# A six-layer recurrent block with attention ahead of it: first norm by four tiles, masks in pieces, and another order of the loop on every engine

### Which function is being tuned?

```python
xn = _layernorm(x, axis=-1)
s = _L0_attn_ref(xn, ...)            # rmsnorm, q/k/v, l2norm, causal softmax, Wo, xn + gate * out
g = _silu(_L0_ffn_ref(xn, ...))
x = x + s * g

# the six layers of _L0_ffn_ref (HEADS 16, DIM_HEAD 64, WINDOW 32)
for i in range(DEPTH):
    x = attn_layer(shift_tokens(x), Wqkv[i], q_scale[i], k_scale[i], Wo[i]) + x
    x = ffn_layer(shift_tokens(x), ln_g[i], ln_b[i], W1[i], b1[i], W2[i], b2[i]) + x

def attn_layer(x, Wqkv, qs, ksc, Wo):
    q, k, v = heads of x @ Wqkv
    q = l2norm(q) * qs; k = l2norm(k) * ksc
    q = q * cos * scale + rotate_half(q) * sin * scale        # k with 1 / scale
    # each window of 32 queries sees its own 32 keys and the 32 before it
    mask = (it < jb) | (it > jb + w) | (jb == -1)
    sim = where(mask, -finfo.max, einsum(q, k) * QK_SCALE)
    out = einsum(softmax(sim), v)
    return out @ Wo

def ffn_layer(x, g, bln, W1, b1, W2, b2):
    xn = (x - mean) / sqrt(var + 1e-05) * g + bln
    a, gate = split(xn @ W1 + b1)
    return a * gelu(gate) @ W2 + b2
```

### Which lines change?

- First phase: x is loaded, normalised and turned by four tiles in place of eight, and the second mean square comes from the variance on POOL, in place of eight squarings on ScalarE (ACT). The DMAs of the identity and the q, k, v weights go ahead of the other constants. The first squares are taken on DVE, the keys are normalised and split ahead of the queries, and the first chunk's second projection has a PSUM area of its own.
- Loop start: pair 0 is copied into `xin` ahead of the rotary table of layer 0, and that table is made in two parts (both are still waited for by the first rotary product).
- Masks: eight products of 64 x 32 by 512 columns write the mask, one for each quarter of the rows and each bank, in place of two of 128 x 128; ACT makes a copy of the edge mask once per pair.
- `weights` runs on POOL alone, four a step; DVE has none.
- All five engines have another order in the loop; POOL and PE run a step further ahead.

Left out of the diff below: removed lines of the order lists of DVE, PE and ACT (they stand in the code above), and the renumbered semaphores that follow the new order.

```diff
     inside = (j >= q) & (j <= q + WIN)
-    first = inside & ((j >= WIN) | (np.arange(P)[:, None] >= WIN))
...
+        def projected(g, n):
+
+            return even[:, 0:BANK] if (g, n) == (0, 1) else aside
...
+                def load_x(g):
+                    at = g * CT % BT * P
+                    sp.dma_start(g_x[:, CT * g:CT * g + CT, :],
+                                 x[row_of(g), at:at + CT * P, :].rearrange("(t p) d -> p t d", p=P)).then_inc(s_x[g], 16)
+
+                load_x(0)
+                sp.dma_start(ident[:, :], c_ident).then_inc(s_id, 16)
+                sp.dma_start(nwc[:, :], norm_w.rearrange("(p a) -> p a", a=1)).then_inc(s_id, 16)
+                sp.dma_start(wg[:, 0:GH * GD], Wq).then_inc(s_gw, 16)
+                sp.dma_start(wg[:, GH * GD:GQK * GD], Wk).then_inc(s_gw, 16)
+                sp.dma_start(wg[:, GQK * GD:GQKV], Wv).then_inc(s_gw, 16)
+                load_x(1)
+                for dst, src in ((tmp_causal, c_causal), (tmp_band, c_band), (keep[:, :], c_keep)):
+                    sp.dma_start(dst, src).then_inc(s_const, 16)
+                sp.dma_start(ltc[:, :], log_t.unsqueeze(0).to_broadcast([P, 1])).then_inc(s_const, 16)
+                sp.dma_start(gatec[:, :], gate.unsqueeze(0).to_broadcast([P, 1])).then_inc(s_const, 16)
+                sp.dma_start(lng[:, :], ln_g).then_inc(s_const, 16)
+                sp.dma_start(lnb[:, :], ln_b).then_inc(s_const, 16)
+                sp.dma_start(wog, Wo_g).then_inc(s_gw, 16)
+                load_x(2)
+                load_x(3)
                 sp.dma_start(rot[:, :, :, :], c_rot).then_inc(s_wl, 16)
                 for n, s in enumerate((q_scale, k_scale)):
                     sp.dma_start(qks[:, :, 2 * n, :],
...
-                def row_norms(r):
-                    pool.wait_ge(a_mv, r + 1)
-                    pool.tensor_tensor(out=g_var[:, :], in0=g_mv[:, :, 1], in1=eps_ln[:, :], op=ALU.add).then_inc(a_ve, 1)
-                    pool.wait_ge(a_ve, r + 1)
-                    pool.tensor_tensor(out=g_rstd[:, :], in0=g_var[:, :], in1=minus_half[:, 0:BT],
+                def norms_of(g):
+
+                    of = slice(CT * (g % 2), CT * (g % 2) + CT)
+                    var, rstd_g, ms = g_mv[:, of, 1], g_rstd[:, of], g_ms[:, of]
+                    pool.wait_ge(a_mv, g + 1)
+                    pool.tensor_tensor(out=g_var[:, of], in0=var, in1=eps_ln[:, 0:CT], op=ALU.add).then_inc(a_ve, 1)
+                    pool.wait_ge(a_ve, g + 1)
+                    pool.tensor_tensor(out=rstd_g, in0=g_var[:, of], in1=minus_half[:, 0:CT],
                                        op=ALU.pow).then_inc(a_rstd, 1)
-                    pool.wait_ge(a_ms, r + 1)
-                    pool.tensor_tensor(out=g_ms[:, :], in0=g_ms[:, :], in1=eps_rms[:, :], op=ALU.add).then_inc(a_rmsv, 1)
-                    pool.wait_ge(a_rmsv, r + 1)
-                    pool.tensor_tensor(out=g_rms[:, :], in0=g_ms[:, :], in1=minus_half[:, 0:BT],
+                    pool.wait_ge(a_rstd, g + 1)
+                    pool.tensor_tensor(out=ms, in0=var, in1=rstd_g, op=ALU.mult).then_inc(a_ms, 1)
+                    pool.wait_ge(a_ms, 3 * g + 1)
+                    pool.tensor_tensor(out=ms, in0=ms, in1=rstd_g, op=ALU.mult).then_inc(a_ms, 1)
+                    pool.wait_ge(a_ms, 3 * g + 2)
+                    pool.tensor_tensor(out=ms, in0=ms, in1=eps_rms[:, 0:CT], op=ALU.add).then_inc(a_ms, 1)
+                    pool.wait_ge(a_ms, 3 * g + 3)
+                    pool.tensor_tensor(out=g_rms[:, of], in0=ms, in1=minus_half[:, 0:CT],
                                        op=ALU.pow).then_inc(a_rms, 1)
...
+                def squared(g):
                     pool.wait_ge(a_p, 2 * g + 2)
...
+                def lengths(g):
...
-                chunk(0)
-                row_norms(1)
+                norms_of(0)
+                norms_of(1)
+                lengths(0)
                 for g in range(1, CHUNKS):
-                    chunk(g)
+                    squared(g)
+                    if g + 1 < CHUNKS:
+                        norms_of(g + 1)
+                    lengths(g)
                 pool.memset(xsT[:, :], 0.0)
...
-                def mean_squares(r):
-                    act.wait_ge(a_xn, r + 1)
-                    if r:
-                        act.wait_ge(a_rms, r)
-                    for t in range(BT):
-                        ins = act.activation(s_all[:, BT * r + t, :], x_all[:, BT * r + t, :], ACT.Square, scale=DIM ** -0.5,
-                                             accum_out=g_ms[:, t:t + 1])
-                    ins.then_inc(a_ms, 1)
...
-                    act.wait_ge(a_n, g + 1)
-                    act.activation(q4r[:, :, 0:2, :], g_nq.unsqueeze(2).to_broadcast([P, CT * GH, 2, GD]), ACT.Copy)
+                    act.wait_ge(a_n, 2 * g + 1)
                     act.activation(k4r[:, :, 0::2, :], g_nk.unsqueeze(2).to_broadcast([P, CT * GKV, 2, GD]), ACT.Copy
+                                   ).then_inc(a_hi, 1)
+                    act.wait_ge(a_n, 2 * g + 2)
+                    act.activation(q4r[:, :, 0:2, :], g_nq.unsqueeze(2).to_broadcast([P, CT * GH, 2, GD]), ACT.Copy
                                    ).then_inc(a_hi, 1)
...
                         act.wait_ge(a_o, T - 1)
                     act.activation(g_rT[:, T % 2, :], odd[:, DIM:2 * DIM], ACT.Copy).then_inc(a_oT, 1)
+                act.wait_ge(s_id, 16 * N_ID)
...
+                def first_squares():
+                    dve.wait_ge(a_p, 2)
+                    dve.tensor_tensor(out=g_sq, in0=g_p, in1=g_p, op=ALU.mult).then_inc(a_sq, 1)
...
                 def qkv(g, n):
-                    if n:
+                    if n == 0:
+                        pe.wait_ge(a_hT, g + 1)
+                    elif g:
                         pe.wait_ge(a_p, 2 * g + 1)
-                    else:
-                        pe.wait_ge(a_hT, g + 1)
                     for t in range(2):
-                        mm = pe.matmul(aside[:, t * GQKV:(t + 1) * GQKV], g_hT[:, (2 * n + t) * P:(2 * n + t + 1) * P], wg,
+                        mm = pe.matmul(projected(g, n)[:, t * GQKV:(t + 1) * GQKV], g_hT[:, (2 * n + t) * P:(2 * n + t + 1) * P], wg,
                                        start=True, stop=True)
                     mm.then_inc(a_qkv, 1)
...
                 def gather(p):
+                    if zero(p):
+                        return
                     pool.wait_ge(x_new, p + 1)
                     after(pool, xT_done, p)
                     pool.tensor_copy(xin[:, :, :], x_all[:, bass.ds(p % PAIRS * 2, 2), :]).then_inc(xin_ready, 1)
                     pool.tensor_tensor(out=pr, in0=pr, in1=rtotal[:, b, HP * g:HP * g + HP].unsqueeze(2)
                                        .to_broadcast([P, HP, KEYS]), op=ALU.mult).then_inc(P_norm[g], 1)
-                pool.tensor_tensor(out=rot_l[:, 0, :, :, :], in0=rot[:, :, :, :],
-                                   in1=qks[:, 0, :, :].unsqueeze(2).to_broadcast([P, 4, BT, HD]),
-                                   op=ALU.mult).then_inc(tab_ready, BT)
+                pool.wait_ge(x_new, 1)
+                pool.tensor_copy(xin[:, :, :], x_all[:, 0:2, :]).then_inc(xin_ready, 1)
+                for lo, hi in ((0, 2), (2, BT)):
+                    pool.tensor_tensor(out=rot_l[:, 0, :, lo:hi, :], in0=rot[:, :, lo:hi, :],
+                                       in1=qks[:, 0, :, :].unsqueeze(2).to_broadcast([P, 4, hi - lo, HD]),
+                                       op=ALU.mult).then_inc(tab_ready, hi - lo)
                 def body(i):
-                    if on(i):
-                        variance(i)
-                        deviation(i)
                     if on(i + 1):
-                        weights(i + 1, 1, 0)
-                    if on(i + 2):
-                        norms(i + 2, 0, 1)
-                        norms(i + 2, 1, 0)
-                        add(i + 2, 1, 0)
-                        norms(i + 2, 1, 1)
-                        add(i + 2, 1, 1)
-                    if on(i + 4):
-                        gather(i + 4)
-                    if on(i + 2):
-                        weights(i + 2, 0, 0)
+                        variance(i + 1)
+                        deviation(i + 1)
+                        add_bias(i + 1)
                     if on(i + 3):
                         add(i + 3, 0, 0)
                         add(i + 3, 0, 1)
-                    if on(i + 4):
-                        table(i + 4)
-                    if on(i + 3):
+                    if on(i + 2):
+                        weights(i + 2, 1, 0)
+                        weights(i + 2, 1, 1)
+                    if on(i + 3):
+                        norms(i + 3, 0, 1)
                         norms(i + 3, 0, 0)
-                    if on(i + 1):
-                        add_bias(i + 1)
-
-                steps(pool, 4, body)
+                        norms(i + 3, 1, 1)
```

(242 more changed lines are left out.)

232 lines of the change are left out of this document (41 added, 191 removed).

### What did one profiled run look like?

The page is one execution under the profiler, slowest core; times in us unless marked ns, Lnnn a source line. Parts: engine busy times, 40 slices in busy tenths (PEclk is TensorE's granted clock), DMA queues, the critical chain, the costliest instruction groups (busy, mean ns, idle before and its releaser), DMA issues. The chain is left out here.

```text
span 1840.0 us, 77662 instructions
## 1 busy us (share of the span) xinstructions
PE 1703.0 (93%) x32320; PEld 1245.9 (68%) x32320; DVE 1596.0 (87%) x2673; ACT 1238.1 (67%) x1912; POOL 1322.2 (72%) x845
## 2 busy tenths in 40 slices
PE   2788679899999999999999999999999999999985
PEld 1566356677777777777777777777777777777764
DVE  3688588899999999999999999999999999999982
ACT  2577356677767777776767767777677776777753
POOL 2111667778878788887878878788787887878860
PEclk9899799999999999999999999999999999999996
DMA  4000121221222222122221222212222121221211
GB/s 131 1 2 1 26 60 45 60 66 51 60 66 58 66 54 63 52 69 63 58 60 42 76 65 58 60 49 62 71 58 61 52 70 52 60 54 46 59 40 48
DMA packets 90279, 101.08 MB, mean 55 GB/s; under 512 B 33394, under 2 KB 48368, under 8 KB 89968
## 3 DMA queue, kind: packets, MB, share of 16 engines
q1 hardware_dynamic: 90224, 100.29, 20.7%
HBM read 20.54 MB, written 1.05 MB: 12 GB/s over the span
## 5 line engine op out<-in xcount | busy, mean ns | idle before, releaser
L957 POOL TENSOR_TENSOR rnorm<-ssm,minus_half 128x16 f32<-128x16 f32 x192 | 601.3, 3138 | 9.9 <-DVE ssm L1249 9.8
L1459 PE MATMUL slot<-wqkv,xsT 128*128 (+1 forms) x1152 | 573.6, 608 | 21.6 <-DVE x L1307 16.0
L950 POOL TENSOR_TENSOR qk<-qk,qk_sin 128x1024 f32<-128x1024 f32 x192 | 453.5, 2363 | 127.1 <-DVE qk_sin L1232 127.1
L1459 PEld LDWEIGHTS slot<-wqkv,xsT 128*128 128x128 f32 x1152 | 194.7, 192 | 137.2 <-issue 101.1
L1258 DVE TENSOR_TENSOR qk<-qk,rnorm 128x1024 f32<-128x1024 f32 x192 | 234.9, 1223 | 36.9 <-POOL qk L950 22.1
L1224 DVE TENSOR_TENSOR qk<-slot,rot_l 128x1024 f32<-128x1024 f32 x192 | 234.0, 1219 | 26.4 <-PE slot L1459 11.3
L1232 DVE TENSOR_TENSOR qk_sin<-slot,rot_l 128x1024 f32<-128x1024 f32 x192 | 233.1, 1214 | 0.0
L1242 DVE TENSOR_REDUCE ss<-squares 128x16 f32<-128x1024 f32 x192 | 227.9, 1187 | 0.0
L1515 PEld LDWEIGHTS slot<-PT,Vw 64*64 64x64 f32 x9216 | 190.2, 136 | 50.0 <-issue 50.0
L1110 ACT ACTIVATE PT<-slot 128x1024 f32<-128x1024 f32 x96 | 98.1, 1022 | 181.1 <-PE slot L1495 181.1
L1527 PEld LDWEIGHTS slot<-wo,oT 128*128 128x128 f32 x1536 | 187.9, 193 | 46.1 <-issue 37.3
(11 more groups left out here) (145 smaller groups left out, 3236.5 us busy)
## 6 DMA issues: line engine op xcount, KB each, us to landing
Vw<-V SPq DMA_DIRECT2D x384, 128.0 KB, 2.3
Vw<-V SPq DMA_DIRECT2D x384, 64.0 KB, 2.0
wqkv<-in_L_ffn_Wqkv SPq DMA_DIRECT2D x30, 256.0 KB
wo<-in_L_ffn_Wo SPq DMA_DIRECT2D x24, 128.0 KB
xs<-x SPq DMA_DIRECT2D x48, 56.0 KB
qk<-in_L_attn_x SPq DMA_DIRECT2D x4, 512.0 KB, 4.3
w<-in_L_ffn_W SPq DMA_DIRECT2D x6, 341.0 KB, 2.9
wqkv<-in_L_ffn_Wqkv SPq DMA_DIRECT2D x1, 1536.0 KB
```

What stands on the lines that cost most here:

```text
L950: pool.tensor_tensor(out=qk[:, b, which, :], in0=qk[:, b, which, :], in1=qk_sin[:, which, :], op=ALU.add).then_inc((uq_done, uk_done)[whic ...
L957: pool.tensor_tensor(out=rnorm[:, b, h], in0=ssm[:, b, h], in1=minus_half[:, h], op=ALU.pow).then_inc((rq_done, rk_done)[which], 1)
L1459: mm = pe.matmul(at[:, BANK * h:BANK * h + BANK], xsT[:, b * P:(b + 1) * P], w, start=True, stop=True)
```

### What were the times without the change?

| | |
|---|---|
| time, median of 3 runs | 1842.31 us (1838.81 to 1843.75) |
| the profiled execution | 1842.14 us, span 1840.0 us |
| busy share of the span | PE 93%, DVE 87%, POOL 72%, ACT 67% |
| first phase | from 0 to about 191 us of the span |
| loop of 48 steps | from about 191 us to about 1800 us |

### What was predicted before the run?

The prediction took TensorE (PE) to set the pace of the steady loop, busy 1335.6 of 1350 us. Masks, first phase and loop start summed to 1842 - 29 - 10 - 4 = 1799 us, range 1775 to 1828 us.

### Faster or slower?

Run time went down by 1.5%.

The changed kernel takes 1815.87 us (median of 4 runs, 1808.48 to 1816.28) against 1842.33 us before (4 runs, 1838.81 to 1843.75): a ratio of 0.9852, 95% interval 0.9829 to 0.9875. It was forecast at 1799 us. The profiled execution took 1815.91 us, with a span of 1813.6 us against 1840.0 us.

What follows compares the result with a forecast made beforehand.

Steps and rivals of the forecast that it cites:

- The first phase: Before the loop: four-tile norms, no squarings, keys first and the second PSUM area save 10 us in all.
- The start: First phase: half the tiles and no squarings start PE's first work near 10 us, not at 17.85 us.
- the term for all behind it: First phase, after PE's first work: keys first and the second PSUM area save some 2 us more.
- The masks: Steady loop: eight overlapping mask pieces cost about one 512-column pass, not two; 0.6 us a step, 29 us over 48 steps.
- the waits I leave as they are: Steady loop: PE's 14.3 us of waits in 1350 us were taken as unchanged, so its shorter list counts in full.
- POOL was no limit: Steady loop: with two more multiplications a step POOL is 90% busy, 28.7 of about 31.9 us, and sets no limit.
- The rival: Loop: POOL delivers late, PE waits over 1 us a step, giving back 50 us or more: about 1850 us; slower 0.10.
- The loop's start: Start of the loop: the copy of pair 0 no longer stands behind the 4.50 us table, saving 4 us.

### Why was the prediction right in the whole, and where its steps missed?

The time was forecast at 1799 us, within 1775 to 1828 us, and came to 1815.87 us. The direction was right, and so was the mechanism of each saving, but the step from PE's shorter list to the time was wrong, and the terms of the sum were off in opposite ways. That they cancelled to within 17 us is luck. The main cause of the measured gain is the first phase, not the masks: with the new first phase alone the kernel took 0.9865 of the time before (0.9839 to 0.9890), where the whole change took 0.9852.

**The first phase: forecast 10 us, measured 20.5 us.** The start was read rightly: with norms by four tiles and no squarings, PE's first product began at 9.28 us, not 17.85 us, which is 8.6 us. Too small was the term for all behind it (keys ahead of queries and the second PSUM area), put at 2 us. The first turn of the keys moved from 37.30 to 25.53 us (11.8 us) and the first tile's residual from 66.2 to 51.0 us (15.2 us), so 6.6 us more were won before the first tile was done. The other 5.3 us came later: the third tile's residual moved from 86.6 to 67.5 us (19.1 us), and the last one's from 190.6 to 170.1 us (20.5 us). The preparation of a chunk of four tiles runs between attention tiles. Where these are narrow (few keys), in tiles 0 to 3 and 8 to 11, a shorter chain is paid again: tiles 8 to 11 took 30.7 us before and 28.3 us after, while tiles 4 to 7, which are wide, took 36.9 and 37.3 us. With queries put ahead of keys again the phase ended 8.1 us later, of which 2.6 us stood at the first tile's residual and 5.5 us came behind it.

**The masks: forecast 0.6 us a step, and that is what PE's list lost.** From start to start they went from 1.06 to 0.45 us a step. The Trainium skill says under "Key Properties" of "TensorEngine Tiling (Array Packing)" that different tiles can load weights and multiply in parallel. By that rule the trace agrees: eight pieces of 386 ns each span 0.41 us together.

**What failed is the step from PE's list to the time, "the waits I leave as they are".** 0.6 us a step would be 29 us, but the steady step fell only from 32.67 to 32.43 us, some 11 us over 48 steps. The new order took away a wait of 0.44 us behind the turned input of the feed-forward part, and set up others, among them 0.27 us ahead of the products with V, 0.28 us behind a stream of scores and 0.15 us behind the turned weights. With the old order the new masks brought the step from 32.65 to 32.26 us, so even there 0.39 of the 0.61 us stayed. With the new order and the old masks it was 33.23 us, longer than before the change. So the new order lost time, and the masks paid for it; the two multiplications moved from DVE to POOL went with the order in all these runs, so their share in the loss stays open. The wait ahead of the products with V was shown to be real by covering it: with one more product pair moved ahead of them, and nothing else changed, the step was 32.16 us. That kernel took 0.9715 of the time before, and 13 us of its 25 us to the changed kernel are in the steady steps.

**POOL was no limit, as argued.** It was put at 90% busy and has 1175.8 of 1350 us, 87%, with four multiplications a step; DVE has 91%, as forecast. The rival, in which PE waits over 1 us a step for POOL, did not occur: no repeated wait of PE on POOL stands in the steady stretch. The repeated waits that did come were on a copy by ACT ahead of the products with V (8.3 us in the stretch) and one of 8.5 us behind the scores, for which the profile names no engine; the prediction left such waits out when it asked only for the load of DVE and POOL.

**The loop's start: forecast 4 us, and nothing of it reached the first residual.** The first turn of pair 0 began 2.4 us behind the end of the first phase, not 5.6 us. But the first residual of the loop came 119.2 us behind it, against 119.1 us before. This is not the order's doing: it came after 113.3 us with the old order, the early copy and the new masks, and after 113.7, 114.3 and 115.1 us in three kernels with the new order and the early copy (with the old masks, with PE's loop begun a step earlier, and with the product pair moved ahead of the products with V). What the changed kernel's trace has in this stretch are longer stops of PE inside its streams of small products, of the kind told next: 12.2 us, against 7.6 us before and 6.8, 9.6 and 10.0 us in those three. So the 4 us were won and lost again to these stops, as far as one trace of each kernel shows.

**The first steps: not in the sum, about 7 us lost.** The lead of 20.3 us at the loop's first residual was 13.4 us at the third. In this part PE stopped within its streams of small products, with no semaphore to wait for; from the loop's start to 380 us there are eight such gaps of 1.8 to 3.0 us, 18.1 us in all, against seven of 1.1 to 2.0 us, 10.1 us in all, before. Where several of them ended, at 219.9, 258.4, 308.6 and 336.2 us, the granted clock fell to 1.2 GHz (at 220.6, 258.2, 309.4 and 336.7 us); it stood there for 37.5 us between 172 and 400 us, against 23.9 us before. Each gap of the changed kernel ended 1.3 to 1.6 us behind the end of a 16 KB packet of the DMA queue that brings instructions, so PE waited there for its code. Longer gaps go with the masks in pieces and not with the order: by the same count they come to 9.4 to 10.5 us in the three kernels with the old masks, one of which has the new order, and to 13.5 to 19.5 us in the five with the pieces, one of which has the old order. Why the pieces make them longer stays open. Beginning PE's loop a step earlier left all eight in place. The loss itself differs from kernel to kernel: from the first to the third residual it took 77.5 us here and 70.5 us before, but 71.2 and 73.7 us in the two kernels that differ from this one only by the moved product pair and by the earlier loop.

In short, 10 us too little for the first phase stood against some 18 us too much for the loop's steps, 4 us for its start and 7 us for its first steps; 2 us more were won at the end, and the sum of 43 us became 26.4 us.

### What carries over to other kernels?

Price a shorter chain at each place where it ends last, not only at the first. Where an engine is 99% busy, what is cut from its list is worth its full length only if every copy that it waits for is still covered: hold the time that each such copy needs between its two products (here 1.30 us, of which ACT's copy is 1.02 us) against the work that stands there (here 1.03 us). And count small overlapping products from start to start, as busy time up to modelled ends gave 49.5 us and 49.7 us for masks that had become 0.6 us a step shorter.

### What did the runs show of the hardware?

- Streams of small products on PE stop for 1 to 3 us when their code is run for the first time, and not in the later passes of a loop: no stall from the fourth step to the 44th in the changed kernel, and one of 1.9 us again at 1764 us, in the code behind the loop. They are waits for instructions: from the loop's start on, the eight traces have 80 gaps of PE of over 1 us, from start to start, that the profile puts down to no other engine, and 79 of them end 1.2 to 1.8 us behind the end of a 16 KB packet of the instruction queue; in the changed kernel that queue moved 26 packets between 172 and 384 us and one between 384 and 1724 us. "Instruction fetch mechanics" in "Runtime: NRT & Kernel Launch" of the Trainium skill says that the sequencer fetches the next block while it runs the current one, and that this is mostly hidden. By that rule the gaps would be small; in this trace eight of them take 1.8 to 3.0 us each, and the measurement decides.
- The clock didn't matter where PE waits on others: with a first 60 us at 0.77 of the clock (half speed from 19.2 to 43.1 us) the first phase ended at 170.1 us, and at 1.00 at 171.1 us with the first phase alone and at 171.3 us with the old masks.
- PE kept its full clock (1.00 from 400 to 1750 us) through all steady steps of the kernel before and the changed one, with waits of up to 0.4 us in them.
